# A MoE decoder layer: ranking tokens and scattering their numbers group by group

**Profiler page.** How to read it: one execution, slowest core, us unless ns; L and a number is a source line. 1 busy time by engine, 2 the same in 40 slices (tenths; PEclk the granted TensorE clock), 3 DMA queues, 4 the chain that set the end, 5 groups by cost and what they waited for, 6 DMA issues and landing times. The chain is left out here.

```text
span 1591.0 us, 23448 instructions
## 1 busy us (share of the span) xinstructions
PE 1332.6 (84%) x6718; PEld 890.2 (56%) x6718; DVE 1204.3 (76%) x1720; ACT 910.7 (57%) x2120; POOL 1071.1 (67%) x915
## 2 busy tenths in 40 slices
PE   5568888997998799789969988996796647999996
PEld 2334655674566557556746755674573435556553
DVE  3899999999999999999999999999951151223221
ACT  3765589569857965886697579456604301222221
POOL 0999898889898887979888898886611001443432
PEclk8577798998999799899979998998997676999998
DMA  6103102021211122121112201121127010222222
GB/s 184 49 34 80 48 29 72 30 73 33 81 49 46 36 72 68 34 81 39 63 34 68 74 28 56 33 81 33 41 92 266 1 31 20 40 44 44 41 45 27
DMA packets 66348, 91.43 MB, mean 57 GB/s; under 512 B 10256, under 2 KB 37904, under 8 KB 66224
## 3 DMA queue, kind: packets, MB, share of 16 engines
q1 hardware_dynamic: 58736, 79.70, 16.1%
q0 software_dynamic: 7488, 10.23, 4.0%
HBM read 75.75 MB, written 14.16 MB: 57 GB/s over the span
## 5 line engine op out<-in xcount | busy, mean ns | idle before, releaser
L988 POOL TENSOR_TENSOR shared<-shared 128x512 f32<-128x512 f32 x512 | 641.1, 1275 | 58.9 <-DVE shared L887 52.3
L887 DVE TENSOR_TENSOR_SCAN shared<-bank,shared 128x512 f32<-128x512 f32 x512 | 622.1, 1215 | 14.9 <-ACT bank L721 9.5
L721 ACT ACTIVATE bank<-shared,a_neg 128x508 f32<-128x508 f32 x512 | 359.4, 705 | 155.3 <-DVE shared L887 155.0
L559 PE MATMUL bank<-ident,shared 128*128 128x128 f32 x2048 | 339.4, 301 | 96.0 <-DVE acc L894 84.9
L559 PEld LDWEIGHTS bank<-ident,shared 128*128 128x128 f32 x2048 | 267.9, 155 | 234.4 <-DVE shared L887 122.0
L894 DVE SCALAR_TENSOR_TENSOR acc<-bank,c_tok,acc 128x512 f32<-128x512 f32 x480 | 351.3, 732 | 19.3 <-PE bank L559 18.0
L1192 POOL DMA_INDIRECT out<-e_y,slot x39 | 61.9, 1586 | 139.8 <-DVE e_y L1305 136.9
L632 ACT ACTIVATE sc<-bank,s_nmax 128x128 f32<-128x128 f32 x256 | 92.6, 390 | 36.9 <-DVE s_nmax L832 36.9
L1267 ACT ACTIVATE e_xT<-e_bank 128x256 f32<-128x256 f32 x39 | 15.0, 384 | 165.2 <-PE e_bank L1206 165.2
L1295 DVE SCALAR_TENSOR_TENSOR e_act<-e_th,e_bank 128x512 f32<-128x512 f32 x39 | 26.8, 688 | 106.9 <-ACT e_th L1278 106.9
L962 POOL TENSOR_TENSOR shared<-shared 128x508 f32<-128x508 f32 (+2 forms) x84 | 96.0, 1143 | 3.0
(11 more groups left out here) (183 smaller groups left out, 2329.9 us busy)
## 6 DMA issues: line engine op xcount, KB each, us to landing
shared<-b_rows SPq DMA_DIRECT2D x128, 256.0 KB, 3.2
ctx_at<-in_ctxT SPq DMA_DIRECT2D x8, 1024.0 KB, 6.9
shared<-in_x SPq DMA_DIRECT2D x8, 512.0 KB, 3.8
x<-in_x SPq DMA_DIRECT2D x8, 512.0 KB, 3.9
xs<-xn SPq DMA_DIRECT2D x8, 512.0 KB, 3.2
out<-x SPq DMA_DIRECT2D x8, 512.0 KB, 3.0
shared<-in_rt_gate SPq DMA_DIRECT2D x1, 4096.0 KB, 16.3
shared<-in_rt_up SPq DMA_DIRECT2D x1, 4096.0 KB, 26.2
```

Of the source, the lines that this page charges most:

```text
L559: ins = nc.tensor.transpose(m.hT[i % HT_BANKS][:, c * P:(c + 1) * P], m.h[:, n % H_RING, c, b * P:(b + 1) * P], m.ident[:])
L721: nc.scalar.activation(m.dA[i % DA_RING].rearrange("p (b t) -> p b t", b=GB)[:, :, 1:P], m.dt[g % 2][:, c, :].rearrange("p (b t) -> p b t" ...
L887: nc.vector.tensor_tensor_scan(m.h[:, n % H_RING, c, :], m.dA[i % DA_RING], m.u[:, i % U_RING, :], 0.0, ALU.mult, ALU.add).then_inc(S["h_r ...
L988: tt(m.u[:, i % U_RING, :], m.dtx[g % 2][:, c, :], m.bb[:, n % B_RING, :], ALU.mult).then_inc(S["u_ready"], 1)
```

**Old kernel.**

| what | value |
|---|---|
| time, median of 3 runs | 1596.04 us (1595.49 to 1596.58) |
| the profiled execution, its own time | 1592.76 us |
| its span | 1591.0 us, mean granted TensorE clock 0.894 |
| busy: PE, DVE, ACT, POOL | 1332.6, 1204.3, 910.7, 1071.1 us |
| DVE scans (L887), 512 | 622.1 us, 1215 ns each |
| POOL multiplications (L988), 512 | 641.1 us, 1275 ns each |
| gathers of the expert loop (L1071), 39 | 992 ns each on POOL |
| indirect additions to the output (L1192), 39 | 1586 ns each on POOL |
| landing of the output store of a group (L379) | 3.0 us from its issue |
| last group's router matmuls, 16 passes of 8 columns | 1.85 us on PE, from 1281.09 us |

**Task.**

```python
x = x + ssm(layernorm(x))
x = x + concat(layernorm(x), attention(q, k, v)) @ W_out.T + b_out    # b_out is one row of 256
h = layernorm(x)
e = argmax(h @ gate_w)                        # 1 of 8, for each of 4096 tokens
routed = swiglu(h * sigmoid(max(h @ gate_w)), rt_gate[e], rt_up[e], rt_down[e])
out = x + swiglu(h, sh_gate, sh_up, sh_down) + routed
```

**Patch.** In every group, a new PE step ("rk") ranks the group's tokens within their experts, on top of a running count `base`; VectorE turns the ranks into places, and POOL scatters the token numbers to a DRAM list `order` in which each expert has a region of fixed size (step "sc", four indirect writes of 128 numbers). The list is filled beforehand with the number of an empty row. The second block works out which rows of the list belong to the 39 tiles, fetches them in one indirect DMA and transposes them once. The 0/1 matrices are no longer stored. Room is made in memory by keeping `b_xo` on one partition; its addition moves from POOL (step "bx") to one more matmul in each of the four accumulations of step "o". The slot tables of all engines are replaced by new ones.

```diff
-    m.b_xo = sb("b_xo", [P, D])
+    m.b_xo = m.w_dt[32:33, 0:D]
...
+    m.before = sb("before", [P, P])
+    m.region = sb("region", [P, GB + 1, E])
+    m.region_i = sb("region_i", [P, E], I32)
+    m.oh = sb("oh", [P, 2 * GB + 1, E])
+    m.place = sb("place", [P, GB], U32)
+    m.token = sb("token", [P, GB], I32)
...
+            nc.gpsimd.iota(m.none, [[1, P]], base=TOKENS, channel_multiplier=0).then_inc(sems["zero"], 1)
+            nc.gpsimd.iota(m.region_i[:], [[CAP, E]], base=0, channel_multiplier=0).then_inc(sems["iota"], 1)
+            nc.gpsimd.memset(m.before[:], 1.0).then_inc(sems["zero"], 1)
+            pool.wait_ge(sems["zero"], 3)
+            nc.gpsimd.affine_select(out=m.before[:], in_=m.before[:], compare_op=ALU.is_gt, fill=0.0, base=0,
+                                    pattern=[[1, P]], channel_multiplier=-1).then_inc(sems["zero"], 1)
...
+    none = a["order"].rearrange("(t r) c -> t (r c)", r=P)
+    assert none.shape[0] <= 3 * P
+    return loads + [(a[name][TOKENS:TOKENS + P, :], m.x1[:, 0, :]) for name in ("xs", "out")] + [
+        (none[t:min(t + P, none.shape[0]), :], m.none[0:min(P, none.shape[0] - t), :]) for t in range(0, none.shape[0], P)]
...
-                elif name == "oh":
-                    sp.wait_ge(S["onehot"], g + 1)
-                    sp.dma_start(a["onehot"][bass.ts(g, P), :], m.small["oh"][:]).then_inc(S["oh_stored"], 16)
...
+            sp.wait_ge(S["scattered"], 16 * GB * GROUPS)
...
-                        ins = mm(o, m.q_up[:, kk, b * P:(b + 1) * P], m.w_xo[:, KD + kk, :], False, kk == KD - 1)
+                        mm(o, m.q_up[:, kk, b * P:(b + 1) * P], m.w_xo[:, KD + kk, :], False, False)
+                    ins = mm(o, m.plus_one[32:33, :].broadcast_to([1, P]), m.b_xo, False, True)
...
+                elif name == "rk":
+                    pe.wait_ge(S["onehot"], g + 1)
+                    wait_read(pe, "rk", 0, g - 1)
+                    row = m.plus_one[0:1, :].broadcast_to([1, P])
+                    blocks = out[:, 0:(GB + 1) * E].rearrange("p (b e) -> p b e", e=E)
+                    mm(blocks, row, m.region[0:1, :, :], True, False)
+                    mm(blocks, m.before[:], m.oh[:, GB:2 * GB + 1, :], False, False)
+                    for b in range(1, GB + 1):
+                        mm(blocks, m.plus_one.broadcast_to([P, P]), m.oh[:, GB - b:2 * GB + 1 - b, :], False, False)
+                    ins = mm(blocks, row, m.base[0:1, :].unsqueeze(1).broadcast_to([1, GB + 1, E]), False, True)
...
-                        dve.wait_ge(S["bias_added"], g + 1)
+                        dve.wait_ge(S["ln2_ready"], GB * (g + 1))
...
-                    wait_count(dve, "oh_stored", 16 * g)
+                    wait_full(dve, "rk", 0, g - 1)
...
-                        ins = ts(v3("oh")[:, b, :], m.first[:], m.small["m8"][:, b:b + 1], None, ALU.is_equal)
+                        ins = ts(m.oh[:, GB + b, :], m.first[:], m.small["m8"][:, b:b + 1], None, ALU.is_equal)
                     ins.then_inc(S["onehot"], 1)
+                elif name == "rk":
+                    wait_full(dve, "rk", 0, g)
+                    wait_count(dve, "scattered", 16 * GB * g)
+                    blocks = bank("rk", 0, g)[:, 0:(GB + 1) * E].rearrange("p (b e) -> p b e", e=E)
+                    at = m.small["eq"][:].rearrange("p (b e) -> p b e", e=E)
+                    nc.vector.tensor_tensor(at, blocks[:, 0:GB, :], m.oh[:, GB:2 * GB, :], ALU.mult
+                                            ).then_inc(S["place"], 1)
+                    nc.vector.tensor_copy(m.base[:], blocks[:, GB, :]).then_inc(bank_free("rk", 0, g), 1)
+                    dve.wait_ge(S["place"], 2 * g + 1)
+                    nc.vector.tensor_reduce(m.small["place"][:], at, AX.X, ALU.add).then_inc(S["place"], 1)
+                    dve.wait_ge(S["place"], 2 * g + 2)
+                    nc.vector.tensor_copy(m.place[:], m.small["place"][:]).then_inc(S["place_ready"], 1)
...
-                elif name == "bx":
-                    pool.wait_ge(S["ln2_ready"], GB * (g + 1))
-                    tt(m.x1[:], m.x1[:], m.b_xo[:].unsqueeze(1).broadcast_to([P, GB, D]), ALU.add).then_inc(S["bias_added"], 1)
...
+                elif name == "sc":
+                    if part == 0:
+                        wait_count(pool, "scattered", 16 * GB * g)
+                        nc.gpsimd.iota(m.token[:], [[P, GB]], base=g * GT, channel_multiplier=1).then_inc(S["tokens"], 1)
+                        pool.wait_ge(S["tokens"], g + 1)
+                        pool.wait_ge(S["place_ready"], g + 1)
+                    nc.gpsimd.indirect_dma_start(a["order"], bass.IndirectOffsetOnAxis(ap=m.place[:, part:part + 1], axis=0),
+                                                 m.token[:, part:part + 1], None).then_inc(S["scattered"], 16)
...
-            @block.sync
-            def _(sp):
-                sp.dma_start(oh[:].rearrange("p (g b) e -> p g (b e)", g=GROUPS),
-                             a["onehot"].rearrange("(g p) c -> p g c", p=P)).then_inc(s_oh, 16)
-
             @block.gpsimd
             def _(pool):
                 gp = nc.gpsimd
-                gp.memset(ident[:], 0.0).then_inc(s_iota, 1)
-                gp.memset(before[:], 1.0).then_inc(s_iota, 1)
-                gp.iota(row_i[:], [[1, P]], base=0, channel_multiplier=0).then_inc(s_iota, 1)
-                gp.iota(token_i[:], [[P, SEQS + 1]], base=0, channel_multiplier=1).then_inc(s_iota, 1)
-                pool.wait_ge(s_iota, 4)
+                gp.iota(lane_i[:], [[0, 1]], base=0, channel_multiplier=1).then_inc(s_iota, 1)
+                gp.iota(steps_i[:], [[P, SEQS]], base=0, channel_multiplier=0).then_inc(s_iota, 1)
+                gp.memset(ident[:], 0.0).then_inc(s_const, 1)
+                pool.wait_ge(s_const, 1)
                 gp.affine_select(out=ident[:], in_=ident[:], compare_op=ALU.not_equal, fill=1.0, base=0,
                                  pattern=[[-1, P]], channel_multiplier=1).then_inc(s_const, 1)
-
-                gp.affine_select(out=before[:], in_=before[:], compare_op=ALU.is_gt, fill=0.0, base=0,
-                                 pattern=[[1, P]], channel_multiplier=-1).then_inc(s_const, 1)
-                pool.wait_ge(s_slots, 2)
+                pool.wait_ge(s_rows, 1)
+                gp.indirect_dma_start(listed[:], None, a["order"].rearrange("(t r) c -> t (r c)", r=P),
+                                      bass.IndirectOffsetOnAxis(ap=row[0:TILES, 0:1], axis=0)).then_inc(s_listed, 16)
+                pool.wait_ge(s_token, 1)
                 for j in range(X_RING):
-                    gather(slot, j, j, s_first)
+                    gather(j, s_first)
                 pool.wait_ge(s_first, 16 * X_RING)

             @block.tensor
             def _(pe):
-                pe.wait_ge(s_oh, 16)
                 pe.wait_ge(s_const, 2)
-                pe.wait_ge(s_ones, 1)
-                flat = oh[:].rearrange("p s e -> p (s e)")
-                nc.tensor.matmul(psum[0][:, 0:SEQS * E], before[:], flat, start=True, stop=True)
-                nc.tensor.matmul(psum[1][:, 0:SEQS * E], ones[:], flat, start=True, stop=True).then_inc(s_counts, 1)
-                pe.wait_ge(s_spread, 3)
-                for t in range(SEQS):
-                    ins = nc.tensor.matmul(psum[2][:, 0:2 * TILES], at_lane[:, t, :],
-                                           at_tile[:, t, :, :].rearrange("p a j -> p (a j)"),
-                                           start=(t == 0), stop=(t == SEQS - 1))
-                ins.then_inc(s_slots, 1)
+                pe.wait_ge(s_rows, 1)
+                nc.tensor.transpose(psum[1][0:1, 0:TILES], owner_f[0:TILES, 0:1], ident[0:TILES, 0:TILES]).then_inc(s_turned, 1)
+                pe.wait_ge(s_numbers, 1)
+                nc.tensor.transpose(psum[0][:, 0:TILES], listed_f[:], ident[0:TILES, 0:TILES]).then_inc(s_turned, 1)

             @block.vector
             def _(dve):
...

                 v = nc.vector
                 v.memset(ones[:], 1.0).then_inc(s_ones, 1)
-                dve.wait_ge(s_iota, 4)
-                link(v.tensor_copy(row[:], row_i[:]))
-                link(v.tensor_copy(token[:], token_i[:]))
-                link(v.tensor_scalar(steps[:], row[:, 0:SEQS], float(P), None, ALU.mult))
+                dve.wait_ge(s_iota, 2)
+                link(v.tensor_copy(lane[:], lane_i[:]))
+                link(v.tensor_copy(steps[:], steps_i[:]))
                 dve.wait_ge(s_ones, 1)
-                dve.wait_ge(s_counts, 1)
-                in_tile = psum[0][:, 0:SEQS * E].rearrange("p (s e) -> p s e", e=E)
-                counts = psum[1][:, 0:SEQS * E].rearrange("p (s e) -> p s e", e=E)
-                for e in range(E):
-                    ins = v.tensor_tensor_scan(incl[:, :, e], ones[:, 0:SEQS], counts[:, :, e], 0.0, ALU.mult, ALU.add)
-                link(ins)
-                total = incl[:, SEQS - 1, :]
-
```

(160 more changed lines are left out.)

**Estimate beforehand.** VectorE was taken to bound the groups, and a serial chain with no overlap the stretch behind the last group. The sum was 1596.0 - 17 (chain) + 7 (groups) = 1586 us, range 1575 to 1596 us.

**After the run.** Change in run time: +0.52%.

The changed kernel takes 1602.59 us (median of 5 runs, 1601.78 to 1605.82), the kernel before 1595.49 us (median of 5, 1592.96 to 1596.58): a ratio of 1.0052, 95% interval 1.0037 to 1.0066, so 0.5% slower. The profiled executions lie 13 us apart rather than 7 us, since 1592.76 us is at the fast end of the one and 1605.82 us the slowest of the other. Where those 13 us arise is read from four points of the two timelines; the last scan of before starts at 1151.38 us, its output store and first gather are those of the earlier trace rows.

A forecast was written before the change was run, and what follows sets the result against it.

The forecast's parts named there:

- serial chain: Behind the last group, last output store to first gather: 36.5 us replaced by 19.6 us, a saving of 17 us.
- 7 us lost in the groups: All groups: added work on VectorE, POOL and PE, new order of the slots included, costs 7 us in all.
- has 15 us idle: In the groups: PE, busy 144.58 us of 160 us, has 15 us idle to set against its added work.
- Some 3.5 us a group: In each group: everything new on PE takes some 3.5 us.
- VectorE's added work: In each group: four small operations, some 0.8 us, 5.6 us over the seven groups before the last.
- The order of the slots: In the groups: new slot order, of no known sign, included in the 7 us the groups pay.
- the landing of the scatters: Behind the last group: 2.5 us, taken from the end of the third gather to the first transpose.
- crossing to the second block: Behind the last group: 0.5 us, from 3.5 us between two SPq issues less the store's 3.0 us landing.
- The way to slower: Scatters and PE work ahead of VectorE's scans: groups grow 3 us, new slots as bad again; 1603 us, slower's chance 0.10.

**Why the prediction was wrong.**

It said 1586 us, 17 us gained in the serial chain behind the groups against 7 us lost in the groups. The kernel took 1602.6 us, 7 us more than before.

- **The main cause, the bias matmul.** The change moved the addition of the cross attention's bias from POOL, where it took 2.36 us of an engine with idle time, to PE, as one more matmul of one row in each of four accumulations. With these matmuls left out, and all else of the change kept, the kernel took 1577.8 us, 15 us less than the kernel before and 25 us less than the changed one. Some 21 us of the 25 us are theirs: 3.0 us in each steady group and 3.3 us more behind the last scan. The rest arose in parts of the kernel that have no bias matmul.
- **The step that failed: that PE "has 15 us idle" in 160 us and so takes in what is added.** This read an average. VectorE waits for single results of PE, and in one group of the changed kernel the addition of the cross attention's output waited 2.2 us, until the bias matmul ahead of it had ended; without the bias matmuls it waited 0.2 us. VectorE was idle 8.1 us in a group instead of 5.1 us without them. It was busy for 96% of that stretch in the kernel before, which makes each such wait a loss. The steady group grew from 143.3 to 146.8 us in the mean of five, and at the last scan the kernel was 19.7 us behind where the whole of the groups had been given 7 us. The granted clock does not explain it: it was 0.98 in most steady groups of the changed kernel and 0.94 in those before.
- **The size of the matmul.** "Some 3.5 us a group" for everything new on PE was too little. The bias matmuls alone take 3.3 us a group (0.83 us each, an estimate from the last group), and the rank step ran 2.0 us in the last group (1314.60 to 1316.6 us). A one-row f32 matmul over 256 columns costs about twice a full one here: with the same bias added by a matmul of 128 rows a tile took 2.15 us instead of 2.55 us (1.72 us without), and the kernel 1594.9 us. The weight loads came 0.33 us late at both changes of height, from 128 rows to one and back. The Trainium skill, "TensorE: Matmul & The Clock Gate", in the section "Why this matters for your kernels", says that a single matmul of 32 rows takes the same time as one of 128. No run here has 32 rows; for one row, in a stream of full-height matmuls, the trace shows 0.83 us against 0.43 us.
- **VectorE's added work** was put at 0.8 us a group and measured 1.35 us, 0.81 us of it the cast of four numbers to integers, which takes 0.17 us in the tail. The ranks and scatters together, with POOL's bias step gone, cost 2.0 us a group: 143.8 us with the bias matmuls left out against 141.8 us for the kernel before in the new order.
- **The order of the slots** was said to give no sign, and was folded into the 7 us as a loss. It is a gain: the kernel before in the new order took 1583.1 us, 9 us less than before, and the changed kernel in the old order 1629.0 us, 26 us more. This gain hid a part of the cost of the two points above. In the kernel before it came with the clock: four groups of 141.5 us with a granted clock of 0.96 to 0.98, one of 143.2 us with 0.94, where the old order gave 143.3 us with 0.94 in every steady group.
- **The serial chain** was right in its mechanism: 36.5 us became 24.1 us, a gain of 12.5 us where 17 us were forecast. The term that was mis-sized is the landing of the scatters, 2.5 us by the gathers' example, with 0.5 us for crossing to the second block. The last one landed after 9.1 us, and the second block started 9.7 us after the last scatter's instruction had ended, 6.7 us more than the 3.0 us forecast; all other terms together were 2.3 us shorter than forecast. With each number in a row of 64 bytes instead of 4, the wait was 2.9 us. The Trainium skill, "DMA: Bandwidth & Descriptors", section "Specifications", says that transfers below 512 bytes are done as read-modify-write. Both widths are below that, and only the narrow ones landed late behind the last group (2.1 to 2.2 us against 5.2 to 9.1 us), so here that bound does not tell early from late landings.
- **The way to slower** was named, groups longer by 3 us rather than 1 us because scatters and new PE work sit ahead of what VectorE waits for, and given a chance of 0.10 with a time of 1603 us. The groups did grow by 3.4 us, and the larger part of it is new PE work, the bias matmuls; what the scatters cost was not measured apart from the rank step. That 1603 us is so close to the measured time is luck: that path also took the new slots as a loss and the chain's gain as 17 us. What would have raised its chance is in the trace of before: in a steady group VectorE already waited 3.1 us for PE, and PE's idle time was 10% in a stage where VectorE's was 4%.

The sum by periods for a steady group, in means of five: 143.3 us before, -1.5 for the new order, +2.0 for ranks and scatters, +3.0 for the bias matmuls, together 146.8 us. The three terms are steps of one path, from the kernel before to the one in the new order, to the changed one without its bias matmuls, to the changed one; so they must add up, and each holds whatever the granted clock did in its step. Leaving the ranks out with the bias matmuls kept gained 2.2 us, which is another measure of the middle term and agrees with it to 0.2 us.

Left open: why writes of 4 bytes land late. In the run with the ranks of all groups but the last left out, the last four of the same width landed after 4.6 to 5.4 us, so width alone does not set it. In the other runs with 4-byte rows and full lists the wait was 7.8 to 9.7 us. Open too is why the granted clock is higher in the new order.

**What to carry to other kernels.**

Where one engine is busy 96% of a stage, price new work on any engine that feeds it as if it were on the path, whatever idle share that engine shows, and look at which waits its results end. When a step is moved to make room in memory, give the move its own term: here it cost some 21 to 25 us, while the rest of the change, the new order of the slots included, gained 15 us. Price a scatter by a scatter of its own width, not by a gather of large rows. Before a gain is put down to the order of steps, set the granted clock of the two kernels side by side, group by group.

**What was not expected of the hardware.**

- A one-row f32 matmul of 256 columns between full-height ones costs 0.83 us, a full-height one that does the same 0.43 us.
- Four back-to-back scatters of 128 numbers of 4 bytes landed 5.2, 7.1, 8.0 and 9.1 us after their issue, and 4.2, 5.3, 6.2 and 7.1 us in the run without the bias matmuls; of 64-byte rows, each after 2.1 to 2.2 us.
- In two of the kernels a steady group took 1.7 us longer where PE was granted 0.94 of its full clock instead of 0.98: 143.2 against 141.5 us, and 145.6 against 143.9 us. In a third it took 143.6 us at 0.95 and at 0.98.
- A cast of 128x4 numbers on VectorE took 0.81 us in the median of the groups and 0.17 us behind the last group, where the other engines stood nearly still; why was not tried.
